# A Flamingo cross-attention and feed-forward kernel: the order of every engine's blocks is laid out anew

## The edit

In every engine's five order functions the same block calls are issued in another order: no block is added, dropped or altered. GpSimd keeps the order of its steady and ninth steps, TensorE of its ninth. Below are the steady orders, the ninth and the GpSimd's first two; the orders of the first, second and eighth steps of the other engines are permuted in the same manner.

```diff
 @block.gpsimd
...
 def first_step_order(k):
-    k.x_var(0); k.x_plus_bias(4); k.load(4); k.load(6); k.load(8); k.load(10); k.load(12); k.load(14)
+    k.x_var(0); k.load(4); k.load(6); k.x_plus_bias(4); k.load(8); k.load(10); k.load(12); k.load(14)
...
 def second_step_order(k):
-    k.x_var(0); k.x_plus_bias(4); k.load(0); k.load(4); k.load(2); k.load(6); k.load(8)
+    k.x_var(0); k.load(2); k.load(0); k.load(4); k.load(6); k.load(8); k.x_plus_bias(4)
...
 @block.scalar
...
 def steady_step_order(k):
-    k.head_exp(0); k.head_probT(0); k.oqT_high(0); k.ctxT_copy(0); k.head_exp(1); k.x_centre(0)
-    k.ctxT_copy(1); k.head_probT(1); k.head_probT(2); k.head_exp(2); k.k_out_0(3); k.group_oT(1)
-    k.head_exp(3); k.x_round(2); k.head_probT(3); k.head_probT(4); k.x2_mag_0(3); k.x2_mag_1(3)
-    k.head_exp(4); k.head_exp(5); k.group_oT(5); k.head_probT(5); k.k_out_1(4); k.head_probT(6)
-    k.up_copy(6); k.xT_high(6); k.head_exp(6); k.up_copy(7); k.head_exp(7); k.gate_tanh(6); k.gate_tanh(7)
-    k.up_copy(8); k.head_exp(8); k.head_probT(8); k.gate_tanh(8); k.head_probT(7); k.up_copy(9)
-    k.head_exp(9); k.q_high(7); k.gate_tanh(9); k.up_copy(10); k.t_mag_0(10); k.q_high(8); k.gate_tanh(10)
-    k.group_oT(9); k.t_mag_1(10); k.t_mag_2(11); k.head_exp(10); k.up_copy(11); k.head_probT(9)
-    k.head_exp(11); k.gate_tanh(11); k.head_probT(10); k.tT_high(12); k.t_mag_0(12); k.t_mag_1(12)
-    k.head_probT(12); k.t_mag_2(13); k.head_probT(11); k.head_exp(12); k.head_exp(13); k.group_oT(13)
-    k.tT_high(14); k.head_probT(13); k.head_exp(14); k.head_probT(14); k.head_exp(15); k.head_probT(15)
-    k.o_round(15)
+    k.head_probT(0); k.ctxT_copy(0); k.oqT_high(0); k.head_exp(0); k.head_exp(1); k.x_centre(0)
+    k.ctxT_copy(1); k.head_exp(2); k.head_exp(3); k.head_probT(1); k.group_oT(1); k.head_probT(2)
+    k.head_probT(3); k.k_out_0(3); k.head_probT(4); k.x_round(2); k.x2_mag_0(3); k.x2_mag_1(3)
+    k.head_exp(4); k.group_oT(5); k.head_exp(5); k.xT_high(6); k.k_out_1(4); k.head_probT(5); k.up_copy(6)
+    k.head_exp(6); k.up_copy(7); k.gate_tanh(6); k.head_probT(6); k.head_exp(7); k.gate_tanh(7)
+    k.head_probT(7); k.up_copy(8); k.head_exp(8); k.gate_tanh(8); k.head_probT(8); k.up_copy(9)
+    k.q_high(8); k.q_high(7); k.gate_tanh(9); k.up_copy(10); k.head_exp(9); k.t_mag_0(10); k.gate_tanh(10)
+    k.t_mag_1(10); k.head_exp(10); k.group_oT(9); k.t_mag_2(11); k.up_copy(11); k.head_probT(9)
+    k.head_probT(10); k.gate_tanh(11); k.head_probT(11); k.head_exp(11); k.tT_high(12); k.t_mag_0(12)
+    k.t_mag_1(12); k.head_probT(12); k.t_mag_2(13); k.head_exp(12); k.group_oT(13); k.head_exp(13)
+    k.tT_high(14); k.head_exp(14); k.head_probT(13); k.head_exp(15); k.head_probT(14); k.o_round(15)
+    k.head_probT(15)
...
 def ninth_step_order(k):
     k.oqT_high(0); k.x2_mag_0(3); k.x2_mag_1(3); k.gate_tanh(6); k.gate_tanh(7); k.gate_tanh(8)
-    k.gate_tanh(9); k.gate_tanh(10); k.t_mag_0(10); k.t_mag_1(10); k.gate_tanh(11); k.t_mag_2(11)
-    k.t_mag_0(12); k.tT_high(12); k.t_mag_1(12); k.t_mag_2(13); k.tT_high(14)
+    k.gate_tanh(9); k.t_mag_0(10); k.t_mag_1(10); k.gate_tanh(10); k.t_mag_2(11); k.gate_tanh(11)
+    k.tT_high(12); k.t_mag_0(12); k.t_mag_1(12); k.t_mag_2(13); k.tT_high(14)
...
 @block.tensor
...
 def steady_step_order(k):
-    k.head_turn(0); k.ctxT_turn(0); k.oqT_turn(0); k.head_score(1); k.head_turn(1); k.y_project(0)
-    k.ctxT_turn(1); k.group_pv(1); k.k_project_even(2); k.head_turn(2); k.k_project_odd(2)
-    k.k_project_even(3); k.head_score(3); k.head_turn(3); k.head_turn(4); k.xT_turn(4); k.k_project_odd(3)
-    k.head_score(5); k.xT_turn(5); k.group_pv(5); k.head_turn(5); k.x2T_turn(5); k.head_turn(6)
-    k.sx_turn(6); k.up_project(5); k.gate_project(5); k.up_project(6); k.q_project_0(6); k.gate_project(6)
-    k.head_score(7); k.head_turn(7); k.head_turn(8); k.up_project(7); k.gate_project(7); k.q_project_1(7)
-    k.up_project(8); k.gate_project(8); k.head_score(9); k.gate_project(9); k.up_project(9)
-    k.head_turn(9); k.group_pv(9); k.head_turn(10); k.gate_project(10); k.v_project_low(10)
-    k.v_project_low(11); k.up_project(10); k.v_project_high(10); k.tT_turn(11); k.v_project_high(11)
-    k.head_turn(12); k.head_turn(11); k.first_score(11); k.down_project_low(12); k.head_score(13)
-    k.down_project_high(12); k.group_pv(13); k.head_turn(13); k.tT_turn(13); k.head_turn(14); k.o_turn(14)
-    k.down_project_low(14); k.down_project_high(14); k.head_turn(15); k.head_score(15)
+    k.head_turn(0); k.ctxT_turn(0); k.oqT_turn(0); k.head_score(1); k.y_project(0); k.head_turn(1)
+    k.head_turn(2); k.ctxT_turn(1); k.group_pv(1); k.k_project_even(2); k.k_project_odd(2); k.head_turn(3)
+    k.head_turn(4); k.head_score(3); k.k_project_even(3); k.xT_turn(4); k.k_project_odd(3); k.group_pv(5)
+    k.head_score(5); k.head_turn(5); k.xT_turn(5); k.x2T_turn(5); k.head_turn(6); k.sx_turn(6)
+    k.up_project(5); k.gate_project(5); k.q_project_0(6); k.up_project(6); k.gate_project(6)
+    k.head_score(7); k.head_turn(7); k.gate_project(7); k.up_project(7); k.head_turn(8); k.q_project_1(7)
+    k.up_project(8); k.gate_project(8); k.head_score(9); k.up_project(9); k.head_turn(9)
+    k.gate_project(9); k.group_pv(9); k.gate_project(10); k.v_project_low(10); k.head_turn(10)
+    k.up_project(10); k.v_project_high(10); k.v_project_low(11); k.tT_turn(11); k.head_turn(11)
+    k.first_score(11); k.down_project_low(12); k.head_turn(12); k.v_project_high(11); k.head_score(13)
+    k.down_project_high(12); k.group_pv(13); k.head_turn(13); k.tT_turn(13); k.o_turn(14); k.head_turn(14)
+    k.down_project_low(14); k.down_project_high(14); k.head_score(15); k.head_turn(15)
...
 @block.vector
...
 def steady_step_order(k):
     k.head_mask(0); k.head_mask(1); k.oqT_low(0); k.x_stats(0); k.y_scale(1); k.head_mask(2)
-    k.x_scales(2); k.x2_stats(2); k.x2_centre(3); k.head_mask(3); k.x2_max(3); k.head_mask(4)
-    k.head_mask(5); k.xT_low(5); k.x2_sum_0(4); k.x2_sub_0(4); k.x2_sum_1(4); k.x2_sub_1(4); k.x2T_copy(5)
-    k.head_mask(6); k.sx_copy(7); k.head_mask(7); k.gate_scale(6); k.q_scale_0(7); k.gate_scale(7)
-    k.t_mul(7); k.head_mask(8); k.head_mask(9); k.t_mul(8); k.gate_scale(8); k.q_scale_1(8); k.t_mul(9)
-    k.gate_scale(9); k.t_scales(9); k.t_mul(10); k.gate_scale(10); k.t_sum_0(10); k.head_mask(10)
-    k.gate_scale(11); k.t_mul(11); k.t_sub_0(10); k.t_sum_1(10); k.t_sub_1(10); k.t_sum_2(11)
+    k.head_mask(3); k.x_scales(2); k.x2_stats(2); k.x2_centre(3); k.x2_max(3); k.head_mask(4)
+    k.head_mask(5); k.x2_sum_0(4); k.xT_low(5); k.x2_sub_0(4); k.x2_sum_1(4); k.x2_sub_1(4); k.x2T_copy(5)
+    k.sx_copy(7); k.head_mask(6); k.gate_scale(6); k.q_scale_0(7); k.head_mask(7); k.gate_scale(7)
+    k.t_mul(7); k.head_mask(8); k.t_mul(8); k.gate_scale(8); k.head_mask(9); k.q_scale_1(8); k.t_mul(9)
+    k.gate_scale(9); k.t_scales(9); k.gate_scale(10); k.t_mul(10); k.head_mask(10); k.gate_scale(11)
+    k.t_sum_0(10); k.t_mul(11); k.t_sub_0(10); k.t_sum_1(10); k.t_sub_1(10); k.t_sum_2(11)
     k.head_mask(11); k.t_sub_2(11); k.v_evac(11); k.tT_low(12); k.t_mul_last(11); k.t_scales(11)
-    k.head_mask(12); k.head_mask(13); k.t_sum_0(12); k.t_sub_0(12); k.t_sum_1(12); k.v_evac(12)
-    k.t_sub_1(12); k.t_sum_2(13); k.t_sub_2(13); k.y2_scale(13); k.head_mask(14); k.tT_low(14)
-    k.o_norm(14); k.o_norm(15); k.o_max(14); k.o_max(15); k.head_mask(15); k.o_scales(15); k.y2_scale(15)
+    k.head_mask(12); k.head_mask(13); k.t_sum_0(12); k.v_evac(12); k.t_sub_0(12); k.t_sum_1(12)
+    k.t_sub_1(12); k.t_sum_2(13); k.y2_scale(13); k.t_sub_2(13); k.head_mask(14); k.tT_low(14)
+    k.o_norm(14); k.o_norm(15); k.head_mask(15); k.o_max(14); k.o_max(15); k.y2_scale(15); k.o_scales(15)
...
 def ninth_step_order(k):
     k.oqT_low(0); k.y_scale(1); k.x2_stats(2); k.x2_centre(3); k.x2_max(3); k.x2_sum_0(4); k.x2_sub_0(4)
     k.x2_sum_1(4); k.x2_sub_1(4); k.x2T_copy(5); k.gate_scale(6); k.gate_scale(7); k.t_mul(7)
-    k.gate_scale(8); k.t_mul(8); k.gate_scale(9); k.t_mul(9); k.gate_scale(10); k.t_mul(10); k.t_scales(9)
-    k.t_mul(11); k.gate_scale(11); k.t_sum_0(10); k.t_sub_0(10); k.t_sum_1(10); k.t_mul_last(11)
-    k.t_sub_1(10); k.t_sum_2(11); k.t_scales(11); k.t_sub_2(11); k.tT_low(12); k.t_sum_0(12)
+    k.gate_scale(8); k.t_mul(8); k.gate_scale(9); k.t_mul(9); k.gate_scale(10); k.t_scales(9); k.t_mul(10)
+    k.gate_scale(11); k.t_sum_0(10); k.t_sub_0(10); k.t_sum_1(10); k.t_mul(11); k.t_sub_1(10)
+    k.t_sum_2(11); k.t_mul_last(11); k.t_sub_2(11); k.t_scales(11); k.tT_low(12); k.t_sum_0(12)
     k.t_sub_0(12); k.t_sum_1(12); k.t_sub_1(12); k.t_sum_2(13); k.t_sub_2(13); k.y2_scale(13)
     k.tT_low(14); k.y2_scale(15)
...
```

(105 more changed lines are left out.)

## The program it belongs to

```python
x = x + tanh(g_xattn) * xattn(layernorm(x), ctx, mask, wq, bq, wk, bk, wv, bv, wo, bo)
x = x + tanh(g_ffn) * ffn(layernorm(x), w_gate, w_up, w_down, up_index, down_index)
# xattn: q = int8_linear(x, wq); k, v = ctx @ wk.T, ctx @ wv.T; softmax(q k / sqrt(32) + mask) v; int8_linear(o, wo)
# ffn:   qx = fp8(x / s); t = silu(qx @ gate) * (qx @ up); qt = fp8(t / st); y = qt @ down
```

## The kernel as it stood

| | before |
|---|---|
| runs, us | 627.8, 633.0, 635.57 (median 633.0) |
| profiled execution, time / span, us | 630.42 / 628.6 |
| granted TensorE clock, mean | 0.943 |
| busy us (share): TensorE, VectorE, ScalarE, GpSimd | 519.7 (83%), 514.7 (82%), 474.2 (75%), 221.2 (35%) |
| chain that ended last: TensorE, VectorE, ScalarE, issue | 49%, 22%, 16%, 7% |

### Its profile

One profiled execution on the slowest core, in us unless ns is written; L12 is line 12 of the kernel. 1 busy time (PEld: TensorE's weight loads), 2 busy tenths in 40 slices (PEclk: granted clock), 3 DMA queues, 4 the chain that ended last, 5 costly groups with the idle time before them and its releaser, 6 DMA issues.

```text
span 628.6 us, 10792 instructions
## 1 busy us (share of the span) xinstructions
PE 519.7 (83%) x3419; PEld 331.1 (53%) x3456; DVE 514.7 (82%) x1290; ACT 474.2 (75%) x1160; POOL 221.2 (35%) x210
## 2 busy tenths in 40 slices
PE   1577797879998999899989999999999987772733
PEld 1565475557655755575557546754675554340311
DVE  2799987979788978888888898889888967976683
ACT  0598999998878888888888887888798857842150
POOL 1333232004542463246233724281337222712310
PEclk9698998989999999999999999999999978967768
DMA  8822423111011101010101010101000000000000
GB/s 284 259 68 73 145 68 114 46 52 35 1 39 47 34 1 52 35 35 1 51 35 35 1 52 35 35 1 51 34 2 1 1 34 1 1 1 33 0 1 34
DMA packets 15241, 28.75 MB, mean 46 GB/s; under 512 B 3793, under 2 KB 5841, under 8 KB 15185
## 3 DMA queue, kind: packets, MB, share of 16 engines
q1 hardware_dynamic: 8640, 14.68, 7.0%
q0 software_dynamic: 3488, 12.85, 6.2%
q10 hardware_dynamic: 3056, 0.54, 0.5%
HBM read 23.87 MB, written 4.19 MB: 45 GB/s over the span
## 4 chain that ended last, share of the span: by engine, by line
PE 49%; DVE 22%; ACT 16%; issue 7%; POOL 2%; ACTq 2%; another core or an unknown queue 0%; DVEq 0%
PE bank_t L826 6%; PE bank_s L767 6%; PE bank_u L787 5%; PE bank_g L787 4%; PE bank_a L780 4%; PE bank_a L774 3%; ACT prob L571 3%; PE bank_o L780 3%; PE bank_g L774 3%; PE bank_o L866 3%; DVE prob L1233 2%; DVE q L1153 2%; PE bank_g L993 2%; ACT rows L597 1%; DVE rows L1271 1%
## 5 line engine op out<-in xcount | busy, mean ns | idle before, releaser
L571 ACT ACTIVATE prob<-prob,neg_max 128x256 f32<-128x256 f32 x256 | 127.1, 504 | 14.5 <-DVE neg_max L1233 14.4
L1233 DVE CUSTOM_DVE_ANT_0 prob<-bank_s,mask_sb 128x256 f32<-128x256 f32 x256 | 95.6, 420 | 12.7 <-PE bank_t L826 7.5
L360 POOL TENSOR_TENSOR up<-up,wgu_scale 128x512 f32<-128x512 f32 (+1 forms) x42 | 52.3, 1245 | 103.1 <-ACT up L551 103.1
L582 ACT ACTIVATE probT<-bank_t 128x512 f32<-128x512 f32 x128 | 74.2, 588 | 14.9 <-PE bank_t L826 11.5
L826 PE MATMUL bank_t<-ident,prob 128*128 128x128 f32 x512 | 78.1, 284 | 8.6 <-ACT prob L571 5.7
L826 PEld LDWEIGHTS bank_t<-ident,prob 128*128 128x128 f32 x512 | 58.2, 143 | 36.9 <-issue 18.8
L767 PE MATMUL bank_s<-kf,qf 32*128 32x256 f32 x512 | 73.4, 404 | 5.0 <-DVE neg_max L1233 4.4
L370 POOL TENSOR_TENSOR up<-gate,up 128x512 f32<-128x512 f32 (+1 forms) x48 | 64.0, 1334 | 21.8 <-DVE up L1295 17.3
L767 PEld LDWEIGHTS bank_s<-kf,qf 32*128 32x128 f32 x512 | 44.2, 186 | 28.2 <-issue 13.8
L375 POOL TENSOR_TENSOR x<-x,y 128x512 f32<-128x512 f32 x14 | 18.1, 1295 | 98.9 <-DVE y L1426 98.9
L485 ACT ACTIVATE mag<-t_sb,ts 128x512 f32<-128x512 f32 (+1 forms) x48 | 32.6, 679 | 23.8 <-DVE ts L1420 19.0
(11 more groups left out here) (200 smaller groups left out, 1164.3 us busy)
## 6 DMA issues: line engine op xcount, KB each, us to landing
x_in<-in_x_dram SPq DMA_DIRECT2D x8, 512.0 KB, 3.4
c_in<-in_ctx_dram SPq DMA_DIRECT2D x8, 512.0 KB, 4.2
out_dram<-x POOLq DMA_DIRECT2D x8, 512.0 KB, 3.2
t_sb<-in_L_ffn_w_down_dram POOLq DMA_DIRECT2D x4, 704.0 KB, 6.0
mask_sb<-in_mask_BxSxS_ff_dram SPq DMA_DIRECT2D x8, 256.0 KB, 4.5
kf<-in_L_xattn_wq_dram SPq DMA_DIRECT2D x1, 1024.0 KB, 7.0
probT<-in_L_xattn_wk_dram SPq DMA_DIRECT2D x1, 1024.0 KB, 12.6
qf<-in_L_xattn_wv_dram SPq DMA_DIRECT2D x1, 1024.0 KB, 16.7
```

The lines of the kernel that those rows point to most:

```text
L360: pool.tensor_tensor(up[:, c % 2, 0:w], up[:, c % 2, 0:w], wu_scale[:, off:off + w], ALU.mult).then_inc(s["u_scaled"], 1)
L571: ins = act.activation(prob[:, head_par, t, :], prob[:, head_par, t, :], ACT.Exp, bias=neg_max[:, head_par, t:t + 1], scale=-1.0, accum_ou ...
L582: act.activation(probT[:, (slot + 3) % 4, :, :].rearrange("p a b -> p (a b)"), T_BANK[(slot + 1) % 2][:, :], ACT.Copy).then_inc(s["turned_ ...
L1233: ins = dve.tensor_tensor_reduce(prob[:, hp, t, :], S_BANK[hp][:, t * L:(t + 1) * L], mask_sb[:, hb, t, :], -1.0, 3.4e38, ALU.add, ALU.min ...
```

## Timing with the edit

The edit saved 1.3% of the run time.

The kernel after takes 621.89 us in the median of 4 runs (620.32 to 622.79) against 630.95 us before (4 runs, 627.8 to 635.57): a ratio of 0.987, 95% interval 0.9834 to 0.9907. That is 9.1 us by the medians, faster clear of noise and inside 2%. The profiled execution took 621.28 us with a span of 619.5 us, against a span of 628.6 us before.

What follows compares the result with a forecast made beforehand. The prediction took TensorE to bound the steady steps, its idle time being all that order could take. From 633 us it subtracted 4 (steady steps), 1 (second step) and 1 (eighth and ninth) for 627 us, range 614 to 640 us.

Steps and rivals of the forecast that it cites:

- What bounds the kernel: Steady steps: TensorE bounds them, busy 57.94 of 60.5 us; a better order can only take its idle 2.6 us.
- How much of the idle time goes: Steady steps: a quarter of TensorE's idle time goes, about 0.6 us a step or 4 us in all.
- The moves that it named: Steady steps: value projection's upper half between a turn and the next score, heads' turns and copies in natural order; about 0.6 us.
- The seam of two steps: Between steps: little moves; earlier rounding could free TensorE's 0.61 us wait, but a 0.75 us scaling now precedes its scales.
- The second step: Second step: ScalarE is busy for 64.89 of 69 us, so its order can give 1 us or so.
- The eighth and ninth steps: Last two steps: latency rules, not load; feed-forward's first maximum and quantising move ahead in the ninth; 1 us together.
- The way to the other side: Steady steps: new ties double TensorE's idle time to 5.2 us, adding 15 us, 648 us; slower by over 2%, chance 0.09.

## Afterwards

### Why the direction was right and its parts were not

The main cause of the measured 9.1 us is TensorE's idle time in the steady steps, which fell from 2.55 to 0.78 us a step at the same busy time (both good to some 0.4 us); the steps shrank from 61.4 to 59.7 us. With the new steady orders alone, all other orders old, the kernel took 616.9 us, a ratio of 0.9814 to the kernel before.

- **What bounds the kernel.** The prediction took TensorE as the bound of the steady steps and its idle 2.6 us a step as the ceiling of a gain. That held: busy time stayed, idle time went.
- **How much of the idle time goes.** The prediction credited a quarter, 0.6 us a step and 4 us in all. This term was mis-sized: the step gained 1.75 us, some 70%, and six steps 10.5 us with the steady orders alone. A quarter rested on no row. The waits that stood in the trace before (0.73 us for a copied block of probabilities, 0.61 us for the rounded rows, 0.26 us for a score's masks, 0.24 us for the scaled half of the down projection) could have been held against the new orders one by one.
- **The moves that it named.** These were half of a value projection, put between a turn and the score that waits for masks, and the heads' copies in natural order. Both act. With the half alone put back to its old place, steps grew from 59.7 to 60.9 us; with one slot's copy alone put back behind the magnitudes of the feed-forward, to 60.1 us.
- **The seam of two steps.** The prediction expected little there: ScalarE's rounding of the attention rows, for which TensorE waited 0.61 us, goes ahead of a copy, but VectorE has the scales for it behind a 0.75 us scaling. This was wrong. The rounding does wait 0.55 us for its scales, but it ends in time, as TensorE has the scores and turns of the seam to do; with the rounding alone put behind the copy again, the turn of the rounded rows waited 1.03 us and steps grew to 60.7 us.
- **The second step.** The prediction credited 1 us because ScalarE was nearly full there (64.89 of 69 us). No gain showed: with the first and second orders alone the ratio was 1.0018 (0.9982 to 1.0054), and the credited 1 us lies at the edge of that interval. In the profile of the whole change the first turn of the rounded rows came 1.8 us later than before, and the first steady step took 63.0 us. A full engine does not say that another order finishes its work sooner.
- **The eighth and ninth steps.** The prediction credited both with 1 us, from blocks that move ahead in the ninth. In the profile they became 3.7 us shorter together, but not through their orders: with these alone the ratio was 1.0029 (0.9996 to 1.0061), and the ninth step did not get shorter in either profile that has its new order (61.0 and 62.1 us against 60.6). With the steady orders alone the eighth step fell from 59.1 to 56.9 us. The further 1.9 us of the whole change go with a higher granted clock in that stretch (0.91 against 0.82), which no run isolates; under the old order of the eighth step other steady orders left it at 55.5 to 57.0 us.
- **The way to the other side.** The prediction's slow case was that new ties between the engines double TensorE's idle time in the steady steps. With the whole set this did not come. But the danger was there: VectorE's steady order alone made the kernel 4.2% slower, TensorE's and ScalarE's without VectorE's 7.1% slower, in part by the clock: a step in which TensorE's granted clock fell to 0.51 for 7 us took 69.3 us, one at full clock 66.0 us. An order is good only against the orders of the other engines.

That the forecast of 627 us came out near the measured 621.9 us was in part luck. By the profiles the steady steps were credited with 6.5 us too little and the last two with 2.7 us too little, while the start, credited with 1 us, lost 5.1 us with the half-clock stretch behind it. The forecast also started from 633.0 us, the median of three runs, where four runs have 630.95 us.

The granted clock belongs to the account of the start. Stretches of the whole change's trace:

```profile
core 0: us, PE busy (x) PEld busy (x) DVE busy (x) ACT busy (x) POOL busy (x), PEclk, DMA share, GB/s
135.00:142.00 7.00, 3.96 (x35) 3.00 (x33) 6.85 (x18) 6.82 (x18) 0.00 (x0) 1.00 0.00 0
142.25:149.00 6.75, 6.75 (x24) 3.59 (x25) 3.21 (x9) 5.21 (x14) 1.43 (x3) 0.53 0.02 4
149.50:156.00 6.50, 6.50 (x51) 5.28 (x50) 6.22 (x21) 3.85 (x13) 2.20 (x4) 1.00 0.00 1
```

TensorE was busy for 3.96 of 7.00 us just before the first turn of the rounded rows, at 142.2 us, and then ran at half clock. At a granted clock of 0.53 the eight score matmuls there took 2.07 us; with the steady orders alone they took 1.13 us at the same place, at full clock. That stretch is why the first steady step took 63.0 us and not 59.7 us: as an estimate, 6.75 us at 0.53 do the work of 3.6 us at full clock. The Trainium skill, "TensorE: Matmul & The Clock Gate", section "What's actually happening", knows two rates of the array, 1.2 and 2.4 GHz; the 2.07 and 1.13 us of the same matmuls are near that factor of two.

The new start brings this stretch with it, whatever the steady orders. In both profiles that have the new start TensorE was busy for 3.74 of the 7 us up to that turn, and the granted clock of the 7 us behind it was 0.51 and 0.53. In all eight profiles with the old start it was busy for 6.06 to 6.29 us, at a clock of 0.76, and had full clock behind the turn. With the steady orders alone, for one, the two stretches read:

```profile
133.00:140.00 7.00, 6.13 (x42) 5.18 (x43) 6.19 (x16) 6.67 (x19) 0.00 (x0) 0.76 0.00 0
139.90:146.50 6.60, 6.41 (x53) 4.35 (x55) 6.02 (x23) 6.33 (x18) 2.96 (x4) 1.00 0.01 4
```

The Trainium skill, "PSUM — Partial Sum Buffer", section "Engine vs sequencer instructions", says that ScalarE, VectorE and GpSimd work their queues strictly first in, first out, and that matmuls start and complete in program order. The traces agree: one copy moved back by six blocks on ScalarE, so that it stands behind 1.1 us of magnitudes, made TensorE's value product wait 1.06 us.

### What to carry to other kernels

Where the busiest engine idles a few per cent, list its waits in one period by name, and hold each against the new place of the block that it waits for: here three waits of 0.3 to 0.7 us in a step each had a move that closed it. Change the orders of all engines of a pipeline as one set and judge them as one; two subsets of a good set lost 4 and 7% here. Take the length of a period from one event that recurs, not from an eye's cut, and judge each kind of step by a run of its own: the steady part alone gave 1.9%, while the start alone and the last two steps alone gave no gain that the runs show.

### What was not expected of the hardware

One and the same kernel moved by 8 us from run to run, in part with the clock that TensorE was granted. In the 13 runs of the kernel before that were taken beside the kernel with only the first and second orders new, 625.51 us went with a mean granted clock of 0.956 and 633.49 us with 0.938; that is nearly as much as the change itself brings. The clock is not all of it: five of these runs at 0.951 lie between 626.84 and 632.21 us. All four runs of the kernel after had 0.932 to 0.939, the four with the steady orders alone 0.947 to 0.956. A difference of a few us in the start or the last two steps of one profiled execution is therefore weak evidence, while the steady steps, where they ran at full clock, came out the same to 0.1 us under the same steady orders: 61.4 us in three profiles with the old, 59.7 us in two with the new.
